# L3 edge pass of a graph network: ScalarE's order of scaled copies, gathered-row copies and evacuations

**Profiler page.** The page is one execution under the profiler, slowest core; times in us unless marked ns, Lnnn a source line. Parts: engine busy times, 40 slices in busy tenths (PEclk is TensorE's granted clock), DMA queues, the critical chain, the costliest instruction groups (busy, mean ns, idle before and its releaser), DMA issues. The chain is left out here.

```text
span 9862.9 us, 201982 instructions
## 1 busy us (share of the span) xinstructions
PE 6408.0 (65%) x43513; PEld 4479.4 (45%) x43514; DVE 6475.1 (66%) x18341; ACT 3235.4 (33%) x10775; POOL 5169.6 (52%) x4618
## 2 busy tenths in 40 slices
PE   5676654677752477777777777113355688888884
PEld 2444432555542266666666666100022344455443
DVE  4777753566653488888888888145533577777775
ACT  1000001100000155555555555000011366666663
POOL 2777762777763156656555565000030377777772
PEclk6888875766665588888888888555555799999997
DMA  2555552444447133333333333235533499999996
GB/s 65 152 152 152 153 152 80 111 116 116 115 112 88 37 83 83 84 83 84 83 83 83 83 84 81 46 99 158 158 44 119 96 150 149 149 148 155 148 149 156
DMA packets 1146394, 1095.31 MB, mean 111 GB/s; under 512 B 289281, under 2 KB 1033308, under 8 KB 1145958
## 3 DMA queue, kind: packets, MB, share of 16 engines
q0 software_dynamic: 306480, 560.26, 29.4%
q1 hardware_dynamic: 587382, 410.08, 15.0%
q10 hardware_dynamic: 252480, 124.41, 4.7%
HBM read 627.94 MB, written 469.43 MB: 111 GB/s over the span
## 5 line engine op out<-in xcount | busy, mean ns | idle before, releaser
L922 POOL DMA_INDIRECT agg<-L3p_msg,L3p_idx x832 | 1392.3, 1673 | 579.7 <-ACT L3p_msg L1043 398.0
L1403 POOL DMA_INDIRECT msg_Gs<-table_s,msg_mi x808 | 816.5, 1010 | 1133.3 <-DMA msg_y<-direction 947.1
L551 POOL DMA_INDIRECT L0u_G<-table_short,L0u_mi x912 | 899.8, 987 | 424.3 <-issue 243.1
L551 POOL DMA_INDIRECT L1u_G<-table_short,L1u_mi x912 | 892.9, 979 | 433.3 <-issue 256.0
L1404 POOL DMA_INDIRECT msg_Gd<-table_d,msg_mi x808 | 839.7, 1039 | 273.5 <-issue 273.5
L1096 PE MATMUL psum<-L3p_prod,L3p_S 128*128 128x480 f32 x1664 | 796.4, 603 | 213.1 <-ACT L3p_prod L1036 182.6
L1679 PE MATMUL psum<-msg_wl,msg_RT 128*128 128x128 f32 (+1 forms) x4848 | 874.3, 329 | 57.9 <-ACT msg_RT L1580 53.0
L1679 PEld LDWEIGHTS psum<-msg_wl,msg_RT 128*128 128x128 f32 (+1 forms) x4848 | 809.7, 242 | 122.3 <-ACT msg_RT L1580 93.0
L1036 ACT ACTIVATE L3p_prod<-L3p_prod,pair_y 128x64 f32<-128x64 f32 x2496 | 635.9, 336 | 1.7 <-DVE L3p_prod L950 1.7
L1654 PE MATMUL psum<-ident,msg_xn 128*128 128x128 f32 x808 | 235.2, 389 | 583.7 <-DVE msg_xn L1439 580.7
L1043 ACT ACTIVATE L3p_msg<-psum 128x480 f32<-128x480 f32 x832 | 474.3, 570 | 383.1 <-PE psum L1096 230.2
(11 more groups left out here) (487 smaller groups left out, 16709.3 us busy)
## 6 DMA issues: line engine op xcount, KB each, us to landing
partial<-L0u_acc SPq DMA_DIRECT2D x228, 320.0 KB
values<-msg_V ACTq DMA_DIRECT2D x202, 320.0 KB
L3p_row<-rows SPq DMA_DIRECT2D x832, 64.0 KB
partial_count<-L1u_acc SPq DMA_DIRECT2D x228, 226.0 KB
att_V<-values ACTq DMA_DIRECT2D x456, 80.0 KB, 2.3
att_V<-values SPq DMA_DIRECT2D x456, 80.0 KB, 2.4
L3p_at<-in_tile SPq DMA_DIRECT2D x832, 32.0 KB
msg_at<-in_attr SPq DMA_DIRECT2D x202, 130.0 KB
```

The costliest lines, as they stand in the source:

```text
L551: pool.indirect_dma_start(G[m][:, j, :], None, table, bass.IndirectOffsetOnAxis(mi[m][:, j:j + 1], 0)).then_inc(gathered[m], 16)
L922: pool.indirect_dma_start(agg[t], bass.IndirectOffsetOnAxis(idx[b][:, t:t + 1], 0), msg[t][:, :], None, compute_op=ALU.add).then_inc(added ...
L1403: pool.indirect_dma_start(Gs[b][:, t, :], None, table_s, bass.IndirectOffsetOnAxis(mi[b][:, t:t + 1], 0)).then_inc(gathered[b], 16)
```

**Starting point.**

| what | before |
|---|---|
| median of three runs | 9850.38 us |
| time of the profiled execution | 9864.68 us |
| its span | 9862.9 us |
| PE / DVE / ACT / POOL busy, share of the span | 65% / 66% / 33% / 52% |
| scatters of the edge pass (L922) | 832, 1392.3 us busy, mean 1673 ns |
| GpSimd's idle time ahead of them | 579.7 us, of it 398.0 us ended by ScalarE's evacuation (L1043) |
| scaled copies (L1036) | 2496, 635.9 us busy |
| evacuations (L1043) | 832, 474.3 us busy, 383.1 us idle before them |

**Reference program.**

```python
w = jax.nn.relu(edge_feature @ W_fc1) @ W_fc2
w0, w1, w2, w3, w4 = jnp.split(w, [64, 128, 160, 192], axis=-1)
src, dst = (edge_index[0], edge_index[1])
xs = s[dst]
xv = v[dst]
out0a = w0 * xs
out0b = w3 * (jnp.einsum('emi,ei->em', xv, sh1) * INV_SQRT3)
out1a = (w1 * xs)[:, :, None] * sh1[:, None, :]
out1b = w2[:, :, None] * xv
out1c = w4[:, :, None] * (jnp.cross(xv, sh1[:, None, :]) * INV_SQRT2)
tp = jnp.concatenate([out0a, out0b, out1a.reshape(E, -1), out1b.reshape(E, -1), out1c.reshape(E, -1)], axis=-1)
agg = jax.ops.segment_sum(tp, src, num_segments=N) / DENOM
```

**Patch.** In ScalarE's program for a group, the second half of the scaled copies, `spread(g, 1)`, moves from between the second and the third evacuation to a place before the copies of the gathered rows. In the last group, which has no next one, it comes before the first evacuation. No instruction is added or taken away, and no other engine's program changes.

```diff
@@ -1047,10 +1047,11 @@
                     spread(g, 0)
                     if more:
                         hidden(g + 1, nb)
+                    spread(g, 1)
+                    if more:
                         copies(g + 1, nb)
                     evacuate(g, 0)
                     evacuate(g, 1)
-                    spread(g, 1)
                     evacuate(g, 2)
                     evacuate(g, 3)
                 hidden(0, 0)
```

**Estimate beforehand.** The prediction took no engine as full and a repeating ring of evacuation, scatter and landing as what binds; 0.35 us times 208 groups, 73 us, off 9850 us gave about 9778 us, 8 times in 10 between 9695 and 9845 us.

**Outcome.** Run time stayed within half a per cent, down by 0.3%.

| what | before | after |
|---|---|---|
| median of seven runs beside each other | 9859.35 us | 9822.62 us (9808.55 to 9838.42) |
| ratio to before, 95% interval | | 0.997 [0.9958, 0.9981] |
| span of the profiled execution | 9862.9 us | 9836.7 us |

The kernel became faster by 0.3%: 30 us by the ratio (19 to 41 us by its interval), 37 us between the two medians. The forecast had the direction and a range that holds the time, but a gain of 73 us, about two to two and a half times what came.

The account below looks back on a forecast made before the run.

Parts of the forecast that it names:

- TensorE waits for the scaled copies in the middle of a group: Edge pass: TensorE's third sum waits for the second half of the scaled copies, 95.2 us over 109 groups.
- the change puts them into ScalarE's idle time: 1.53 us of scaled copies go into 1.27 us idle ahead of the gathered-row copies, which start about 0.26 us later.
- Gross, 0.87 us a group, 181 us: Edge pass: TensorE's whole wait ahead of the third sum, 0.87 us times 208 groups, counted as 181 us gross gain.
- 0.35 us a group, 73 us: Edge pass: the estimated part of the gross gain that arrives, 0.35 us times 208 groups, 73 us.
- the fourth evacuation would soon wait for its own scatter: ScalarE in the edge pass: the fourth evacuation, made earlier, soon waits for its scatter to land; no size given.
- The ring: Edge pass: evacuation, scatter, landing, next evacuation repeats, with ScalarE's order in the middle; a group takes 9.25 us.
- The DMA engines, busy 0.91 of the time, leave 173 us at the very most: Edge pass: DMA engines at 0.91 leave 0.83 us a group, 173 us, as the most that can be gained.
- The other side: Landings already hold the ring; later gathered-row copies delay the first evacuation 0.26 us a group, 54 us, 9904 us; slower: 0.09.

**Why the gain was smaller than forecast.**

The main cause of the outcome: the changed order takes away TensorE's wait for the second half of the scaled copies, but ScalarE, early at its evacuations, runs into message buffers (one for each of the four tiles of a group) whose last scatter into DRAM has not landed. Its wait for landings rose from 149.8 to 541.3 us in the pass, the wait of TensorE's sums for ScalarE stayed (182.6 us before, 189.5 after), and of the 73 us forecast some 30 us came. With two message buffers for each tile the same change of order was worth 74.7 us (9721.83 to 9647.13 us), and with scatters of half the bytes, the other half of the sums left out, 84.5 us (9709.39 to 9624.89 us).

Point by point:

- *TensorE waits for the scaled copies in the middle of a group; the change puts them into ScalarE's idle time, and the third sum no longer waits for ScalarE.* Right about the copies: the third sum's 182.6 us of waiting for them are gone. Not right about ScalarE: the third and fourth sums wait 62.7 and 22.1 us for evacuations instead, and the first sum waits 104.6 us for its own scaled copies, which stand behind a fourth evacuation that waits for a landing. Only with fewer landing waits does the step hold whole: TensorE's sums then wait 88.4 us for the scaled copies in the old order, and 1.7 us or none in the new. The idle time, ahead of the copies of gathered rows, was also read from one row, 1.27 us; over the pass it was 239.8 us, 1.16 us a group, for 1.53 us of scaled copies.
- *Gross, 0.87 us a group, 181 us.* Here the sum was mis-sized first. The wait itself is there, 182.6 us, but only 88.4 us of it are the order's own cost: that is what is left, in two different kernels, when landings hardly hold ScalarE. The other 94 us go when the landing waits go; they were waits of the second evacuation (116.1 us in the pass), which ScalarE, working in a fixed order, passed on to the scaled copies behind it. The forecast saw that these waits are passed on, and counted them as gained; after the change they are passed on through the evacuations (84.9 us) and the first half of the scaled copies (104.6 us).
- *Of it, 0.35 us a group, 73 us, arrives.* This is the step that failed: measured were 0.18 us a group (9.19 to 9.01 us). The forecast said that the fourth evacuation would soon wait for its own scatter, and set no size against it. Added up by place in the group along ScalarE's timeline, the fourth evacuation's wait for landings went from about 33 to about 300 us. The ring through it (evacuation, scatter, landing, next evacuation) takes two groups: from the start of a fourth scatter to the fourth evacuation that needs its buffer, on average 6.24 us; from there over ScalarE's work to the next first evacuation, 4.28 us; to the first scatter, 1.51 us; to the fourth scatter, 5.97 us. Of that the new order shortens directly only ScalarE's piece, from 4.54 us: 0.26 us for two groups, 0.13 us each, or 27 us for 208 groups. The rest of the 0.18 us came from shorter scatters, which nobody forecast and no run explains. That the 73 us lie near the 74.7 and 84.5 us of the kernels with fewer landing waits is chance, as they were taken as a share of the 181 us.
- *The DMA engines, busy 0.91 of the time, leave 173 us at the very most.* Wrong as a ceiling. With two buffers for each tile and the new order the kernel took 211 us less than before (9858.35 to 9647.13 us), and in the same 400 us of the pass the DMA engines went from 148 to 168 GB/s at shares of 0.91 and 0.99: 13.5% more bytes, where the share rose by 9%.
- *The other side: the copies of gathered rows, later, push the first evacuation back.* They were later, and VectorE waited 142.5 us for them. With the scaled copies put behind them instead, that wait went, VectorE's wait for TensorE grew by as much, and the time stayed (9822.09 against 9822.62 us). So undoing the lateness gains nothing here; what the copies cost by themselves was not measured.

The Trainium skill (Perfetto Trace Analysis, section "DMA Instruction — SWDGE (GPSIMD)") says that the recorded end of a DMA that GpSimd issues is the end of making its descriptors, not of moving the data. The trace agrees: one fourth scatter of the changed kernel is on record for 1.55 us, and the evacuation that waited for its buffer started 7.15 us after it. Whoever reads GpSimd's busy share (52% of the whole program's span) as the load of the scatters misses the ring.

What stays open: how the 6.31 us that a fourth scatter took on average to its landing, where an evacuation waited for it, divide between waiting in the DMA queues and moving. With half the bytes they are 3.96 us, but no run takes a scatter by itself. Open too is how much of the gain goes with TensorE's shorter busy time (1751.9 to 1732.6 us in the pass, at a granted clock of 0.97 and 0.99 in the same 400 us).

**What to carry to other kernels.**

When an in-order engine both feeds a consumer and refills buffers that a DMA empties, reordering its work moves it along a ring; follow the ring over as many turns as it takes to close (two groups here), and add up the pieces that the reordering doesn't touch before sizing the gain. A wait that a row puts down to an engine may be another engine's wait for a landing, passed on; what the order itself costs is what is left when the landing is out of the way (88.4 of 182.6 us here). Where waits are passed on, a row of waits is no price: landing waits fell by 442.7 us with a second set of buffers under the new order, and the time by 175 us. And the buffers came first here: a second set of message buffers alone brought 137 us (9858.35 to 9721.83 us), and made the reordering worth twice as much (74.7 us, where it was worth 30 to 37 us with one set).

**What the runs showed of the hardware that was not expected.**

- GpSimd's time for a scatter did not follow its bytes: with the old order the mean was 1680 ns with half rows and 1673 ns with whole ones, and the shortest 1552 ns with both. (With the new order the means were 1695 and 1598 ns, the half rows the longer.) What the bytes changed was the landing: evacuations waited 42.3 us for it in the pass with half the bytes and 541.3 us with all of them, both with the new order, and a fourth evacuation that waited started on average 3.96 and 6.31 us after its scatter.
- A DMA share of 0.91 in a window still left room for 13.5% more bytes, 168 in place of 148 GB/s, of the same transfers. With scatters of half the bytes and the new order the share was 0.76 at 110 GB/s. So between these runs the share moved less than the bytes, and what it left below 1 was not the room that was left.
